# A cross-attention layer whose first projections, operand stacks and maxima are made inside the last two self-attention batches

## The edit

The buffers and semaphores of the first cross-attention batch are allocated before self-attention (class `CrossEarly`). Inside batch 6 of self-attention, at steps 1 to 6, stand the four key projections, the transposes of the normed x and the query projection of cross batch 0, with their splits on GpSimd and VectorE, and their bounces on SP; the two stacks are loaded behind the shift rows of batch 7. Inside batch 7, at steps 0, 1, 2 and 4, stand the value projections; GpSimd places them. 20 of the 32 units of maxima of the first group stand at its end, four at each of five places: steps 6 and 7, and ahead of the last `pv`, `attnT` and `out`; they use two PSUM banks, where the prologue uses three. The cross-attention block then begins with the other 12 units. The second buffer of keys of self-attention gets a tile of its own, which GpSimd fills at the start, as it does `b_v_aug` and `b_zeros`, until now filled by VectorE in the prologue.

```diff
-        self_attention(nc, a, t, psum, s, tables, cross, own)
         tables.allocate_weights(sb, sem)
-        cross_attention(nc, a, t, psum, s, cross, tables)
+        with ExitStack() as middle:
+            early = CrossEarly(nc, lambda name, shape, dt=F32: middle.enter_context(nc.sbuf_tensor(name, shape, dt)), sem)
+            self_attention(nc, a, t, psum, s, tables, cross, own, early)
+            cross_attention(nc, a, t, psum, s, cross, tables, early)
...
+class CrossEarly:
+
+
+
+    ITEMS = {(6, 1): [("ck", 0)], (6, 2): [("ck", 1)], (6, 3): [("ck", 2)], (6, 4): [("ck", 3)], (6, 5): [("cx", 0)],
+             (6, 6): [("cq", 0)], (7, 0): [("cv", 0)], (7, 1): [("cv", 1)], (7, 2): [("cv", 2)], (7, 4): [("cv", 3)]}
+
+    UNITS = {(7, 6): range(0, 4), (7, 7): range(4, 8), (7, "last"): range(8, 12), (7, "pv"): range(12, 16),
+             (7, "attnT"): range(16, 20)}
+    N_UNITS = 20
+
+    def __init__(self, nc, sb, sem):
+        self.nc = nc
...
+        self.kf, self.krest = sb("b_kf", [P, 2, CW]), sb("b_krest", [P, 2, CW])
...
+        self.v_new = sb("b_v_new", [P, KT, D])
+        self.v_aug = sb("b_v_aug", [P, KT, H, 32])
...
+    def split_chunk(self, pool, own, c):
+        nc, kf, krest, kparts = self.nc, self.kf, self.krest, self.kparts
+        lo, hi = CHUNKS[c]
+        own(nc.gpsimd.tensor_tensor(krest[:, c % 2, 0:hi - lo], kf[:, c % 2, 0:hi - lo], kparts[:, 0, lo:hi], ALU.subtract))
+        own(nc.gpsimd.tensor_tensor(kparts[:, 1, lo:hi], krest[:, c % 2, 0:hi - lo], self.zeros[:, 0:hi - lo], ALU.add))
+        nc.gpsimd.tensor_tensor(kparts[:, 2, lo:hi], krest[:, c % 2, 0:hi - lo], kparts[:, 1, lo:hi], ALU.subtract)\
+            .then_inc(self.k_split, 1)
+
+    def place_v(self, half):
+        nc = self.nc
+        c = half * H // 2
+        for lo, hi, n in ((0, KT - 1, P), (KT - 1, KT, tile_rows(KT - 1))):
+            ins = nc.gpsimd.tensor_copy(self.v_aug[0:n, lo:hi, c:c + H // 2, 0:HD],
+                                        self.v_new[0:n, lo:hi, c * HD:(c + H // 2) * HD].rearrange("p k (h d) -> p k h d", h=H // 2))
+        ins.then_inc(self.v_placed, 1)
+
+
+def self_attention(nc, a, t, psum, s, tables, cross, pre, early):
...
         qsts = [t["qst"], sb("a_q_stack1", [P, H, T], BF16)]
-        ksts = [t["kst"][:, :, j * T:(j + 1) * T] for j in range(2)]
+        ksts = [t["kst"][:, :, 0:T], sb("a_k_stack1", [P, H // 2, T], BF16)]
...
+                if b == B - 2:
+                    for c, (lo, hi) in enumerate(CHUNKS):
+                        sp.wait_ge(early.k_split, c + 1)
+                        bounce_parts(sp, early.k_scr[:, :, lo:hi], early.kparts[:, :, lo:hi], 1,
+                                     early.k_bounced if c == 3 else early.chunks_bounced)
+                    sp.wait_ge(early.q_split, 1)
+                    bounce_parts(sp, early.q_scr, early.qparts[:], 0, early.q_bounced)
...
+                if b == B - 2:
+                    sp.wait_ge(early.q_bounced, BOUNCES * 16)
+                    sp.wait_ge(early.chunks_bounced, 3 * BOUNCES * 16)
+                    sp.wait_ge(early.k_bounced, BOUNCES * 16)
+                    sp.wait_ge(st_full, T_.now("scores"))
+                    for half, done in ((0, early.half_stacked), (1, early.stacked)):
+                        for which, operand, scr in ((0, qsts[0], early.q_scr), (1, t["kst"], early.k_scr)):
+                            load_stack(sp, operand, scr, which, slice(4 * half, 4 * half + 4), done)
...
+                if b == B - 2:
+                    def own(ins):
+                        ins.then_inc(pool_own, 1)
+                        pool.wait_ge(pool_own, T_.up("pool_own"))
+
+                    pool.wait_ge(early.var_ready, 1)
+                    nc.gpsimd.tensor_tensor(s["rstd"][:], s["ve"][:], t["neg_half"][:], ALU.pow).then_inc(early.rstd_ready, 1)
+                    for c in range(4):
+                        pool.wait_ge(early.kf_ready, c + 1)
+                        early.split_chunk(pool, own, c)
+                if b == B - 1:
+                    pool.wait_ge(early.v_evacuated, 4)
+                    early.place_v(0)
+                    early.place_v(1)
...
                         nc.gpsimd.memset(qsts[1][:], 0.0).then_inc(stack_cleared, 1)
+                        nc.gpsimd.memset(ksts[1].bitcast(F32)[:], TWO_ONES).then_inc(stack_cleared, 1)
+                nc.gpsimd.memset(early.v_aug[:], 1.0).then_inc(early.ones_set, 1)
+                nc.gpsimd.memset(early.zeros[:], 0.0).then_inc(early.ones_set, 1)
+                pool.wait_ge(early.ones_set, 2)
                 tables.order_weights(pool)
...
+            def early_norm(n):
+                def x(q):
+                    return t["x"][:, q, :]
+
+                if n == 0:
+                    layer_stats(nc, own, x, s, early.var_ready)
+                elif n == 1:
+                    layer_scale(nc, dve, own, x, s, early.rstd_ready, 1)
+                    dve.sem_inc(early.xn_ready, 1)
+
+            def early_units(units):
+
+                for u in units:
+                    q, c, hh = u // (4 * GH), u // GH % 4, u % GH
+                    dve.wait_ge(early.max_full, u + 1)
+                    nc.vector.tensor_reduce(out=early.chunk_max[:, 0, q, hh % 2 * 2 + hh // 2, c:c + 1],
+                                            in_=psum[:, 2 + u % 2, 0:CHUNKS[c][1] - CHUNKS[c][0]],
+                                            axis=AX.X, op=ALU.max).then_inc(early.max_done, 1)
...
@@ -580,15 +702,23 @@
                 for n in range(STEPS):
                     if further:
                         norm(b + 2, n)
+                    if b == B - 2:
+                        early_norm(n)
                     if more:
                         maxima(UNITS_AT[n])
                     kind = ITEMS_AT.get(n)
                     if kind and shown(kind, more, further):
                         item(kind, (n - 3) // 2)
+                    for it in early.ITEMS.get((b, n), ()):
+                        early_item(*it)
+                    early_units(early.UNITS.get((b, n), ()))
                 if more:
                     item("m")
+                early_units(early.UNITS.get((b, "last"), ()))
                 item("pv", G - 1)
+                early_units(early.UNITS.get((b, "pv"), ()))
                 item("attnT")
+                early_units(early.UNITS.get((b, "attnT"), ()))
...
+            def early_item(kind, g):
+                n = T_.up("item")
+                act.wait_ge(prep_full, n)
+                if kind == "ck":
+                    lo, hi = CHUNKS[g]
+                    wait(act, early.k_split, g - 1)
+                    nc.scalar.activation(early.kf[:, g % 2, 0:hi - lo], prep[:, 0:hi - lo], ACT.Identity, bias=cross.bk[:])
+                    nc.scalar.activation(early.kparts[:, 0, lo:hi], prep[:, 0:hi - lo], ACT.Identity, bias=cross.bk[:])\
+                        .then_inc(early.kf_ready, 1)
+                    act.wait_ge(early.kf_ready, g + 1)
+                    act.sem_inc(prep_free, 1)
...
+                    if g == 3:
+                        k = tile_rows(KT - 1)
+                        nc.scalar.activation(early.v_new[0:k, KT - 1, :], prep[0:k, 0:D], ACT.Copy).then_inc(early.v_evacuated, 1)
+                    else:
+                        nc.scalar.activation(early.v_new[:, 4 * g:4 * g + 4, :], prep[:, 0:4 * D].rearrange("p (k d) -> p k d", k=4),
+                                             ACT.Copy).then_inc(early.v_evacuated, 1)
+                    act.wait_ge(early.v_evacuated, g + 1)
+                    act.sem_inc(prep_free, 1)
...
+                    for it in early.ITEMS.get((b, n), ()):
+                        early_item(*it)
...
+            def early_item(kind, g):
+                T_.up("item")
+                pe.wait_ge(prep_free, T_.now("item", 1))
+                if kind == "ck":
+                    if g == 0:
+                        pe.wait_ge(cross.w_loaded, cross.N_W * 16)
+                        pe.wait_ge(cross.ctx_loaded, 16)
+                    lo, hi = CHUNKS[g]
+                    last = nc.tensor.matmul(prep[:, 0:hi - lo], cross.wkv[:, 0:D], cross.ctxT[:, lo:hi], start=True, stop=True)
+                elif kind == "cx":
+                    pe.wait_ge(early.xn_ready, 1)
+                    for q in range(QT):
+                        last = nc.tensor.transpose(prep[:, q * P:(q + 1) * P], s["xn"][:, q, :], ident[:])
+                elif kind == "cq":
+                    last = nc.tensor.matmul(prep[:, 0:T], cross.wq[:], early.xT[:], start=True, stop=True)
+                elif kind == "cv":
+                    for j, kt in enumerate(range(4 * g, min(4 * g + 4, KT))):
+                        k = tile_rows(kt)
+                        last = nc.tensor.matmul(prep[0:k, j * D:(j + 1) * D], cross.ctxT[:, kt * P:kt * P + k], cross.wkv[:, D:2 * D],
+                                                start=True, stop=True)
```

(161 more changed lines are left out.)

## The program it belongs to

```python
def _L0_xattn_ref(x, y, Wq, bq, Wkv, bkv, Wo, bo):
    q = x @ Wq + bq                       # x: [8, 256, 128], y: [8, 1601, 96]
    kv = y @ Wkv + bkv
    k, v = jnp.split(kv, 2, axis=-1)      # 16 heads of 8
    attn = jnp.einsum('bhqd,bhkd->bhqk', q, k) * scale
    attn = jax.nn.softmax(attn, axis=-1)
    out = jnp.einsum('bhqk,bhkd->bhqd', attn, v)
    return out.transpose(0, 2, 1, 3).reshape(B, SQ, D_EMBED) @ Wo + bo

x = x + _L0_attn_ref(_layernorm(x), ...)
x = x + _L0_xattn_ref(_layernorm(x), ctx_768, ...)
x = x + _L0_ffn_ref(_layernorm(x), ...)
```

## The kernel as it stood

| | |
|---|---|
| measured time, median of 3 | 1735.83 us (1734.9 to 1739.72) |
| profiled execution: its time, its span | 1737.37 us, 1735.6 us |
| busy share of the span | PE 88%, DVE 65%, ACT 53%, POOL 32% |
| granted TensorE clock, mean of the span | 0.946 |
| 270 to 300 us: busy PE, DVE, ACT; clock | 20.11, 6.30, 10.34 us; 0.73 |
| 300 to 330 us: busy PE, DVE, ACT; clock | 12.04, 6.78, 4.92 us; 0.50 |
| 330 to 360 us: busy PE, DVE, ACT; clock | 28.13, 27.33, 6.80 us; 0.64 |

### Profiler output for the unedited kernel

One profiled execution on the slowest core, in us unless ns is written; L12 is line 12 of the kernel. 1 busy time (PEld: TensorE's weight loads), 2 busy tenths in 40 slices (PEclk: granted clock), 3 DMA queues, 4 the chain that ended last, 5 costly groups with the idle time before them and its releaser, 6 DMA issues. The chain is left out here.

```text
span 1735.6 us, 29544 instructions
## 1 busy us (share of the span) xinstructions
PE 1531.3 (88%) x10917; PEld 833.4 (48%) x10941; DVE 1122.9 (65%) x2533; ACT 917.8 (53%) x1996; POOL 556.7 (32%) x692
## 2 busy tenths in 40 slices
PE   1667676599999999999999999699999998899998
PEld 1344343244444444444444544466666766544444
DVE  4745443487878787878878784556666655365554
ACT  1323233066677767677767767255555555343343
POOL 4010101121120303030303000578887788143331
PEclk9988887599999999999999999899999999799999
DMA  4222310803232323323222320000000000000001
GB/s 104 70 56 46 66 37 14 148 16 100 49 100 49 100 49 95 54 73 55 60 63 48 101 34 2 11 1 2 1 1 1 1 1 1 4 20 20 23 20 34
DMA packets 76978, 75.04 MB, mean 43 GB/s; under 512 B 12196, under 2 KB 66340, under 8 KB 75940
## 3 DMA queue, kind: packets, MB, share of 16 engines
q1 hardware_dynamic: 76836, 73.16, 19.1%
HBM read 42.47 MB, written 30.16 MB: 42 GB/s over the span
## 5 line engine op out<-in xcount | busy, mean ns | idle before, releaser
L1140 DVE TENSOR_REDUCE b_chunk_max<-psum 128x1 f32<-128x400 f32 (+1 forms) x1024 | 540.4, 570 | 161.4 <-PE psum L1346 154.2
L1275 ACT ACTIVATE b_prob<-psum 128x512 f32<-128x512 f32 (+1 forms) x832 | 450.4, 594 | 181.7 <-PE psum L1385 176.7
L1346 PE MATMUL psum<-k_stack,q_stack 128*128 128x400 bf16 (+1 forms) x1024 | 286.2, 343 | 21.0 <-DMA k_stack<-b_k_scratch 16.8
L1355 PE MATMUL psum<-b_prob,b_v_aug 128*32 128x256 f32 (+1 forms) x3328 | 265.8, 391 | 1.7 <-ACT b_prob L1275 0.4
L1385 PE MATMUL psum<-q_stack,k_stack 128*128 128x256 bf16 (+1 forms) x1664 | 253.8, 274 | 3.7 <-ACT b_prob L1275 3.3
L1385 PEld LDWEIGHTS psum<-q_stack,k_stack 128*128 128x128 bf16 (+1 forms) x1664 | 145.4, 99 | 122.8 <-ACT b_prob L1275 75.0
L1544 POOL TENSOR_SCALAR c_prob<-c_prob,c_rec 128x128 f32<-128x128 f32 (+1 forms) x256 | 192.5, 770 | 8.9 <-POOL c_kT L1553 8.3
L1959 DVE TENSOR_TENSOR e_hg<-e_gl,e_gate 128x512 f32<-128x512 f32 x124 | 123.4, 1018 | 88.3 <-PE psum L2007 83.9
L1627 DVE SCALAR_TENSOR_TENSOR c_turned<-psum,c_bias,c_tab 128x256 f32<-128x256 f32 x256 | 106.1, 476 | 112.0 <-PE psum L1760 112.0
L1662 ACT ACTIVATE c_prob<-psum,c_mneg 128x128 f32<-128x128 f32 (+1 forms) x256 | 104.3, 419 | 136.3 <-DVE c_mneg L1604 136.3
L1346 PEld LDWEIGHTS psum<-k_stack,q_stack 128*128 128x128 bf16 x1024 | 99.6, 98 | 131.9 <-DVE b_chunk_max L1140 97.4
(11 more groups left out here) (216 smaller groups left out, 1982.6 us busy)
## 6 DMA issues: line engine op xcount, KB each, us to landing
k_stack<-b_k_scratch SPq DMA_DIRECT2D x32, 600.4 KB, 10.2
b_k_scratch<-b_kparts SPq DMA_DIRECT2D x7, 1200.8 KB, 4.4
b_k_scratch<-b_kparts SPq DMA_DIRECT2D x7, 800.5 KB, 6.1
b_ctxT<-in_ctx SPq DMA_DIRECT2D x8, 600.4 KB, 11.9
e_w<-in_L_ffn_re_w SPq DMA_DIRECT2D x62, 64.0 KB, 1.9
a_scratch<-a_parts SPq DMA_DIRECT2D x16, 192.0 KB, 2.2
k_stack<-a_scratch SPq DMA_DIRECT2D x16, 192.0 KB, 4.7
q_stack<-b_q_scratch SPq DMA_DIRECT2D x32, 96.0 KB, 2.3
```

Source lines behind the costliest of these rows:

```text
L1140: nc.vector.tensor_reduce(out=chunk_max[:, half, q, column4(hh), c:c + 1], in_=max_bank(v)[:, 0:w], axis=AX.X, op=ALU.max).then_inc(max_do ...
L1275: nc.scalar.activation(prob[0:k, buf, par * 2 * T:(par + 1) * 2 * T], st_bank(v, par)[0:k, :], ACT.Exp, scale=HD ** -0.5).then_inc(exp_don ...
L1346: nc.tensor.matmul(max_bank(T_.now("unit"))[:, 0:hi - lo], queries_of(qst, h, slice(q * P, q * P + P)), keys_of(kst, h, slice(lo, hi)), st ...
L1355: last = nc.tensor.matmul(pv[32 * hh:32 * hh + 32, :], v_aug[0:k, kt, g * GH + hh, :], prob[0:k, buf, c:c + T], start=(kt == 0), stop=(kt ...
```

## On the chip

The edit saved 1.6% of the run time.

| | before | changed |
|---|---|---|
| median | 1735.74 us (1734.9 to 1739.72, 4 runs) | 1708.12 us (1707.96 to 1709.62, 4 runs) |
| ratio to before | | 0.9837, 95% interval 0.9824 to 0.9851 |
| profiled execution: time, span | 1737.37 us, 1735.6 us | 1708.21 us, 1706.4 us |
| busy share: PE, DVE, ACT, POOL | 88%, 65%, 53%, 32% | 89%, 66%, 54%, 33% |

The kernel became 27.6 us faster.

What follows compares the result with a forecast made beforehand. Only order was taken to bound the kernel around the change: batch 7 of self-attention alone, then the cross-attention prologue. Saving 46 us less charges of 8, 5 and 9 gave 24 us less: 1712 us, range 1702 to 1723 us.

Steps and rivals of the forecast that it cites:

- The prologue's 46 us: Last update of x to the maximum over 32 units: 53.5 us shrinks to about 7.5 us, taking away 46 us.
- The stack loads arrive in time: Stacks are asked for at the start of batch 7 and expected before step 6.
- The way in which the time could have ended on the other side: Late stack loads, some 12 us wait at step 6, and single `prep` bank, 13 us beyond charge: together 25 us, leaving 1737 us.
- Batches 6 and 7, charged 22 us: Moved work paid where it lands: 8 us in batch 6, 5 us in batch 7, 9 us for the 20 units.
- The projections of batch 6: Moved into batch 6, partly filling its waits, each copied out of the one `prep` bank before the next: charged 8 us.
- The value projections: Three in batch 7, 2.1 us each at the low clock, partly filling waits: 5 us charged for batch 7.
- The 20 units charged 9 us: Some 0.55 us each with two banks, 11 us; waits at the end of batch 7 hide about 2.
- The fills on GpSimd: Fills moved to GpSimd fall into its idle time; no cost charged.
- The sum: Whole kernel: 46 - 8 - 5 - 9 = 24 us less.

## Looking back

### Why the prediction was right, and where its terms were not

The forecast was 1712 us with a range of 1702 to 1723 us; the kernel took 1708.12 us. The main cause of the gain is the one that was named: most of the prologue of the cross-attention, which ran with nothing beside it, is gone from the path. From the last update of x to the maximum over the 32 units it took 53.9 us and takes 7.3 us, 46.6 us less. What it costs elsewhere is 20 us, up to that same point. A unit is below one matmul and one VectorE maximum of it; a stack load brings the operands of these matmuls back from DRAM; `prep` is the one PSUM bank through which the small projections and transposes pass, one after the other.

- **The prologue's 46 us.** The forecast left 7.5 us of that stretch, the start of the block and 12 units, and so took off 46 us; measured 46.6 us. Putting parts of the work back splits it. With the 20 units in the prologue again that stretch was 16.9 us, 9.6 us longer. With the stack loads there as well it was 29.3 us, another 12.3 us, and the whole kernel took 1721.76 us against 1708.65 us. The other 24.6 us, up to the 53.9 us of before, are what is left of the moved work (layer norm, projections, splits, and the writes to DRAM); that remainder was not tried alone.
- **The stack loads arrive in time.** The forecast expected them before step 6 of batch 7, and so it was: they are issued from 282 us on, the first unit runs at 296 us without waiting for them, and batch 7 without units is 20.07 us without the loads and 20.08 us with them. This is the piece that came free: 13.1 us gained for nothing. The way in which the time could have ended on the other side, late loads and a clogged `prep` bank, did not happen.
- **Batches 6 and 7, charged 22 us: mis-sized.** The forecast had 8 us for the projections in batch 6 and 14 us for value projections and units in batch 7. Measured 6.4 and 7.8 us, 14.1 us. The projections of batch 6 were charged 8 us and cost 6.4 us: 4.85 us of matmuls (0.89, three times 0.94, 0.44 and 0.70 us), all at full clock, and two waits of 0.94 us for `prep`, together a little more than the batch grew. The forecast started from the lengths at the low clock of the prologue, 1.70 us for a key projection, and though it allowed for a higher clock, it took 15 us of matmuls down to perhaps 10 us; with the value projections they are 8.7 us. The value projections were charged 5 us and cost about 1 us (batch 7 without the units took 20.08 us, before the change 19.13 us): TensorE was busy 3.2 us longer there and idle 2.2 us less, so they went mostly into waits that this short batch already had.
- **The 20 units charged 9 us: mis-sized.** With them batch 7 took 26.88 us and without them 20.08 us, 6.8 us, or 0.34 us a unit. The prologue pays 0.48 us a unit. The length charged for a unit was right: in batch 7 VectorE's 20 maxima take 10.7 us, 0.54 us each, where 0.55 us was charged. What was too small is the part that waits hide, 3.9 us and not the 2 us that two short waits of TensorE suggested; VectorE's wait of 3.04 us ahead of the last update (0.35 us now) is among them. So the units gain 2.8 us up to the maximum (2.6 us in a second pair of profiles) and not 0.6 us. In the whole time this is within the noise: 1706.73 us with them and 1709.09 us without, with intervals that overlap.
- **The fills on GpSimd were said to fall into its idle time: wrong.** GpSimd was idle, but VectorE was not free of it. While GpSimd filled `b_v_aug`, 5.64 us, a CAST of VectorE on the path took 3.85 us in place of 0.80 us. With the fills moved to a later wait of GpSimd the CAST took 0.79 us, the first update of x came 3.1 us earlier, and the kernel took 1703.67 us where the kernel before took 1736.8 us. With the same fill in 13 parts the CAST took 0.68 us, that update came 5.1 us earlier (about 1 us of it because the matmuls behind the split became fast sooner, which the fills need not have caused) and the kernel took 1705.1 us. The lengths of the CAST and the start of the update show the cause; in the whole time the intervals of these two overlap with that of the changed kernel. The Trainium skill, "SBUF — State Buffer", section "Who interferes with whom", states that GpSimd shares a pair of ports with VectorE, and that against a VectorE instruction in a mode that uses both pairs, which a cast can enter, whoever issues first has the shared pair for the whole instruction. The two runs agree with that rule. An earlier CAST took 2.23 us where it had taken 1.34 us; it ended 0.3 us after the small fill of the second buffer of keys, which is new there, but that fill was not tried alone.
- **The sum.** 46.6 less 14.1 for the two batches less 4.4 for the start less 1.2 for batches 1 to 5 makes 26.9 us, and 2.3 us that the rest of the program was shorter make the 29.2 us between the two profiled spans; the medians give 27.6 us. The forecast of 24 us charged 8 us too much for the two batches and 4.4 us too little for the start. The main mechanism was the one forecast; that the time came out as near as 4 us is in part luck, since errors of both signs, 8 and 4.4 us, stand behind it.

Left open: 0.8 us of the start, before the first instruction of self-attention (VectorE's first statistics start at 19.30 us in place of 18.51 us, and at 18.96 to 19.29 us in six more profiles that hold the change). Open too are the 1.2 us of batches 1 to 5: a second profile of the changed kernel has 152.31 us there, less than the 152.89 us of before, but five kernels made from it have 153.92 to 154.58 us.

### What to carry to other kernels

A prologue that nothing overlaps is dear twice: it is serial, and here it left TensorE at the low clock (0.50), so the work in it shrinks when it is moved between the steps of a loop that ends before it (a key projection from 1.70 to 0.94 us). The transfers that it waits for are the part to move first: here 12.3 us of wait went, and the loop got no longer; arithmetic that fills the same engines gives back a good part of what it gains (9.6 us taken from the prologue, 6.8 us paid in the batch). When a fill or a copy is moved to an idle GpSimd, look at what VectorE does meanwhile: cut a long fill in parts or put it where VectorE has nothing on the path.

### What the runs showed of the hardware that was not expected

- Beside a fill of 5.64 us on GpSimd a CAST of VectorE took 3.85 us, and the end of one GpSimd instruction doesn't always release it: in three of five profiles with the long fill the CAST (3.83 to 3.85 us) also sat out the next fill of 0.43 us, and in the other two (3.47 us) it came in between, and that fill showed 0.71 us. Between 13 short fills it came in at once, 0.68 us.
- A subtraction with both inputs in SBUF took 0.69 us beside fills and 0.99 to 1.02 us beside GpSimd's copies. The section of the Trainium skill named above, "SBUF — State Buffer", "Who interferes with whom", says that such an instruction contends with a GpSimd instruction that reads SBUF and not with one that only writes; the two numbers agree.
- The end of the rotary attention takes 30.6 to 30.9 us in six profiles and 33.6 to 33.7 us in two, one of them the kernel before. The granted clock of that stretch was 0.94 in all six and 0.85 in both long ones. A difference of 3 us between single profiles can be no more than that.
- The moment at which the matmuls near the start become fast moves between profiles, and not with the start of the work alone. With the fill in 13 parts the split ended at 45.5 us and the matmuls became fast at 47.6 us; with the fills moved away it was 46.6 and 53.1 us; in the kernel before, 45.0 and 51.1 us. What sets it was not tried.
